# Two row factors and a variance moved from VectorE to ScalarE, and the low part of an inverse scale taken from PSUM, in a quantised feed-forward

## The edit

ScalarE makes `f1_slot` after it has rounded y, `f2_slot` after it has rounded the hidden rows, and `var` after it has normalised the hidden rows. VectorE writes the inverse scale into three groups of columns of `pack`, now in full float32, and after the transpose subtracts ScalarE's rounded copy from PSUM in the rows of the third group (`inverse_low`). The first product waits for that subtraction. The diff leaves out the renamed semaphores and the memset of `pack` without its bitcast.

```diff
--- before.py
+++ after.py
...
@@ -2212,7 +2212,7 @@
     var, r12 = (ph.sb(n, [P, TB]) for n in ("var", "r12"))
     y = ph.sb("y", [P, 2, TB, D])
     amax, step1, qs = (ph.sb(n, [P, TB]) for n in ("amax", "step1", "qs"))
-    pack, invT = ph.sb("pack", [P, P], F32R), ph.sb("invT", [P, P], F32R)
+    pack, invT = ph.sb("pack", [P, P]), ph.sb("invT", [P, P], F32R)
     qT = ph.sb("qT", [P, BLK], BF16)
     f1_slot, f2_slot = ph.sb("f1_slot", [P, 2, TB]), ph.sb("f2_slot", [P, 2, TB])
     act_out, u = ph.sb("act_out", [P, TB, H1]), ph.sb("u", [P, 2, TB, H1])
...
@@ -2304,11 +2304,11 @@
         def _(pe):
             def turn(i, p):
                 pe.wait_ge(round_done, i + 1)
-                pe.wait_ge(inv_lo_done, i + 1)
+                pe.wait_ge(pack_in_done, i + 1)
                 after(pe, invT_done, i)
                 for t in range(TB):
                     pe.transpose(turned_q[:, bass.ts(t, P)], low_half(y[:, p, t, :]), ident16[:, :])
-                pe.transpose(turned_inv, pack[:, :].bitcast(F32), res.ident[:, :]).then_inc(qT_ps, 1)
+                pe.transpose(turned_inv, pack[:, :], res.ident[:, :]).then_inc(qT_ps, 1)
 
             def first(s):
                 pe.wait_ge(invT_done, s + 1)
...
@@ -2365,12 +2365,18 @@
                 for t in range(TB):
                     op = act.activation(y[:, p, t, :], y[:, p, t, :], ACT.Copy, bias=MAGIC16, scale=qs[:, t:t + 1])
                 op.then_inc(round_done, 1)
+                act.activation(f1_slot[:, p, :], step1[:, :], ACT.Copy, scale=wmean[:, 0:1]).then_inc(f1_done, 1)
+
+            def variance(i):
+
+                act.wait_ge(moments_done, i + 1)
+                act.activation(var[:, :], moments[:, :, 1], ACT.Copy, bias=EPS * EPS, scale=1.0 + EPS).then_inc(var_done, 1)
 
             def turned(i):
                 act.wait_ge(qT_ps, i + 1)
                 after(act, m_ps, i * TB)
                 act.activation(qT[:, :], turned_q, ACT.Copy, bias=-HALF16).then_inc(qT_done, 1)
-                act.activation(invT[:, :], turned_inv, ACT.Copy).then_inc(invT_done, 1)
+                act.activation(invT[:, :], turned_inv, ACT.Copy).then_inc(invT_hi_done, 1)
 
             def gelu(s, p, which):
                 act.wait_ge(f1_done, s + 1)
...
@@ -2384,6 +2390,8 @@
                 act.wait_ge(hqs_done, s + 1)
                 for t in range(TB):
                     act.activation(u[:, p, t, :], u[:, p, t, :], ACT.Copy, bias=MAGIC16, scale=qs_h[:, t:t + 1]).then_inc(hround_done, 1)
+                after(act, sum_done, s - 1)
+                act.activation(f2_slot[:, p, :], step_h[:, :], ACT.Copy, scale=wmean[:, 1:2]).then_inc(f2_done, 1)
 
             def turned_hidden(s):
                 for k in range(2):
...
@@ -2408,12 +2416,17 @@
                 if n >= 2:
                     turned_hidden(s - 2)
                 normalise(s, p)
+                if n + 3 < NB:
+                    variance(s + 3)
                 if n >= 1:
                     quantise_hidden(s - 1, 1 - p)
 
+            variance(0)
             quantise(0, 0)
             turned(0)
-            run_pairs(act, step, NB)
+            variance(1)
+            variance(2)
+            run_pairs(act, step, NB, last=4)
             turned_hidden(NB - 2)
             quantise_hidden(NB - 1, 1)
             turned_hidden(NB - 1)
...
@@ -2440,9 +2453,6 @@
                 for t in range(TB):
                     op = dve.bn_aggr(moments[:, t, :], stats[:, t, :])
                 op.then_inc(moments_done, 1)
-                dve.wait_ge(moments_done, i + 1)
-                after(dve, r12_done, i)
-                dve.tensor_scalar(var[:, :], moments[:, :, 1], 1.0 + EPS, EPS * EPS, ALU.mult, ALU.add).then_inc(var_done, 1)
 
             def normalise(i, p):
                 dve.wait_ge(r12_done, i + 1)
...
@@ -2456,19 +2466,21 @@
                 dve.wait_ge(affine_done, i + 1)
                 dve.tensor_reduce(amax[:, :], y[:, p, :, :], AX_X, ALU.max, apply_absolute_value=True).then_inc(amax_done, 1)
                 dve.wait_ge(amax_done, i + 1)
+                after(dve, f1_done, i)
                 dve.tensor_scalar(step1[:, :], amax[:, :], EPS, 1.0 / 127.0, ALU.max, ALU.mult).then_inc(step_done, 1)
                 dve.wait_ge(step_done, i + 1)
                 after(dve, round_done, i)
                 dve.reciprocal(qs[:, :], step1[:, :]).then_inc(qs_done, 1)
-                after(dve, gelu_done, (i - 1) * TB)
-                dve.tensor_scalar(f1_slot[:, p, :], step1[:, :], wmean[:, 0:1], None, ALU.mult).then_inc(f1_done, 1)
                 dve.wait_ge(qs_done, i + 1)
                 after(dve, qT_ps, i)
-                dve.tensor_scalar(pack[:, 0:64].rearrange("p (g n) -> p g n", g=2)[:, :, 0:TB], qs[:, :].unsqueeze(1).to_broadcast([P, 2, TB]),
-                                  wscale[:, 0:1], None, ALU.mult).then_inc(inv_hi_done, 1)
-                dve.wait_ge(inv_hi_done, i + 1)
-                dve.scalar_tensor_tensor(out=pack[:, 64:64 + TB], in0=qs[:, :], scalar=wscale[:, 0:1], in1=pack[:, 0:TB].bitcast(F32),
-                                         op0=ALU.mult, op1=ALU.subtract).then_inc(inv_lo_done, 1)
+                dve.tensor_scalar(pack[:, 0:96].rearrange("p (g n) -> p g n", g=3)[:, :, 0:TB], qs[:, :].unsqueeze(1).to_broadcast([P, 3, TB]),
+                                  wscale[:, 0:1], None, ALU.mult).then_inc(pack_in_done, 1)
+
+            def inverse_low(i):
+
+                dve.wait_ge(invT_hi_done, i + 1)
+                low = slice(64, 96)
+                dve.tensor_tensor(invT[low, :], turned_inv[low, :], invT[low, :].bitcast(F32), ALU.subtract).then_inc(invT_done, 1)
 
             def hidden_stats(s, t):
                 dve.wait_ge(gelu_done, s * TB + t + 1)
...
@@ -2497,12 +2509,11 @@
                 dve.wait_ge(u_done, s * TB + TB)
                 dve.tensor_reduce(amax_h[:, :], u[:, p, :, :], AX_X, ALU.max, apply_absolute_value=True).then_inc(hamax_done, 1)
                 dve.wait_ge(hamax_done, s + 1)
+                after(dve, f2_done, s)
                 dve.tensor_scalar(step_h[:, :], amax_h[:, :], EPS, 1.0 / 127.0, ALU.max, ALU.mult).then_inc(hstep_done, 1)
                 dve.wait_ge(hstep_done, s + 1)
                 after(dve, hround_done, s * TB)
                 dve.reciprocal(qs_h[:, :], step_h[:, :]).then_inc(hqs_done, 1)
-                after(dve, sum_done, s - 1)
-                dve.tensor_scalar(f2_slot[:, p, :], step_h[:, :], wmean[:, 1:2], None, ALU.mult).then_inc(f2_done, 1)
 
             def residual(s, p):
                 dve.wait_ge(o_ps, s + 1)
...
@@ -2523,6 +2534,8 @@
                 for t in range(TB):
                     hidden_stats(s, t)
                 hidden_moments(s)
+                if n + 1 < NB:
+                    inverse_low(s + 1)
                 if n + 2 < NB:
                     normalise(s + 2, p)
                 if n + 3 < NB:
...
@@ -2555,6 +2568,7 @@
                 normalise(i, i)
                 if i == 0:
                     quantise_scales(0, 0)
+                    inverse_low(0)
             statistics(2)
             run_pairs(dve, step, NB, last=4)
             hidden_scales(NB - 1, 1)
```

More of the change, by code:

```diff
@@ L2231, in phase_quantised_ffn @@
              "stats_done", "moments_done", "var_done", "r12_done", "y_done", "scaled_done", "affine_done",
-             "amax_done", "step_done", "qs_done", "f1_done", "inv_hi_done", "inv_lo_done", "round_done", "qT_ps", "qT_done", "invT_done",
+             "amax_done", "step_done", "qs_done", "f1_done", "pack_in_done", "invT_hi_done", "round_done", "qT_ps", "qT_done", "invT_done",
              "m_ps", "gelu_done", "hstats_done", "hmoments_done", "hvar_done", "hrstd_done", "shift_done", "norm_done",
@@ L2237, in phase_quantised_ffn @@
      stats_done, moments_done, var_done, r12_done, y_done, scaled_done, affine_done,
-     amax_done, step_done, qs_done, f1_done, inv_hi_done, inv_lo_done, round_done, qT_ps, qT_done, invT_done,
+     amax_done, step_done, qs_done, f1_done, pack_in_done, invT_hi_done, round_done, qT_ps, qT_done, invT_done,
      m_ps, gelu_done, hstats_done, hmoments_done, hvar_done, hrstd_done, shift_done, norm_done,
@@ L2536, in _ @@
             dve.memset(ones[:, :], 1.0).then_inc(ones_done, 1)
-            dve.memset(pack[:, :].bitcast(F32), 0.0).then_inc(pack_done, 1)
+            dve.memset(pack[:, :], 0.0).then_inc(pack_done, 1)
             dve.tensor_copy(ident16[:, :], res.ident[:, :]).then_inc(ident16_done, 1)
```

## The program it belongs to

```python
def act_quant_fake(x):
    scale = 127.0 / jnp.clip(jnp.max(jnp.abs(x), axis=-1, keepdims=True), EPS, None)
    return jnp.clip(jnp.round(x * scale), -128.0, 127.0) / scale

def weight_quant_fake(w):
    scale = 1.0 / jnp.clip(jnp.mean(jnp.abs(w)), EPS, None)
    return jnp.clip(jnp.round(w * scale), -1.0, 1.0) / scale

def bitlinear(x, w, b):
    dqx = x + jax.lax.stop_gradient(act_quant_fake(x) - x)
    dqw = w + jax.lax.stop_gradient(weight_quant_fake(w) - w)
    return jnp.einsum('btd,hd->bth', dqx, dqw) + b

# the fourth phase; x is the residual, 8192 rows of 128; the hidden rows have 512
h = layernorm(_layernorm(x), ln1_w, ln1_b)
h = bitlinear(h, w1, b1)
h = jax.nn.gelu(h, approximate=False)
h = layernorm(h, ln2_w, ln2_b)
x = x + bitlinear(h, w2, b2)
```

## Where the time went without the edit

| what | value |
|---|---|
| median of 3 runs | 2064.88 us |
| profiled execution, its time | 2065.3 us |
| profiled execution, its span | 2063.0 us |
| whole span: PE, DVE, ACT, POOL busy | 1458.5, 1384.4, 769.6, 765.4 us |
| 1190 to 1220 us (steady part of the phase): PE, DVE, ACT, POOL busy | 15.82, 28.52, 22.68, 27.00 of 30 us |
| the same stretch: granted TensorE clock | 0.61 |

### Its profile

How to read it: one execution, slowest core, us unless ns; L and a number is a source line. 1 busy time by engine, 2 the same in 40 slices (tenths; PEclk the granted TensorE clock), 3 DMA queues, 4 the chain that set the end, 5 groups by cost and what they waited for, 6 DMA issues and landing times. The chain is left out here.

```text
span 2063.0 us, 36979 instructions
## 1 busy us (share of the span) xinstructions
PE 1458.5 (71%) x9237; PEld 1184.7 (57%) x9247; DVE 1384.4 (67%) x4771; ACT 769.6 (37%) x1928; POOL 765.4 (37%) x788
## 2 busy tenths in 40 slices
PE   5999788886999999256645455387344884776665
PEld 4888577776999999144432333266343663454433
DVE  4888688865555555155558999778686453775675
ACT  3777533322333333011116777554221221232222
POOL 1222066662000000677618988511475003650000
PEclk9999899998999999577765656589555997786566
DMA  5111011112111111222210000022211222331000
GB/s 208 41 41 36 16 38 41 39 43 59 55 52 53 53 51 51 59 64 64 58 36 0 1 0 0 11 82 72 103 37 51 66 68 62 96 95 34 20 28 28
DMA packets 98535, 103.83 MB, mean 50 GB/s; under 512 B 13925, under 2 KB 74359, under 8 KB 97561
## 3 DMA queue, kind: packets, MB, share of 16 engines
q1 hardware_dynamic: 84112, 69.43, 10.9%
q0 software_dynamic: 12288, 25.19, 4.1%
q10 hardware_dynamic: 2056, 8.34, 1.0%
HBM read 69.48 MB, written 33.42 MB: 50 GB/s over the span
## 5 line engine op out<-in xcount | busy, mean ns | idle before, releaser
L1913 DVE TENSOR_TENSOR i_hid<-i_silu,i_bank_u 128x512 f32<-128x512 f32 x140 | 96.3, 688 | 150.9 <-ACT i_silu L1875 150.9
L1291 POOL DMA_INDIRECT routed_rows_in<-f_xhat,f_row_slot x128 | 124.5, 973 | 63.1 <-issue 35.7
L1367 POOL DMA_INDIRECT b_gathered_y<-routed_rows_out,b_row_slot x128 | 124.9, 976 | 48.8 <-issue 35.6
L1849 PE MATMUL i_bank_y<-down_sb,i_hid 128*128 x1120 | 136.3, 275 | 0.0
L1875 ACT ACTIVATE i_silu<-i_bank_g 128x512 f32<-128x512 f32 x140 | 83.7, 598 | 139.3 <-PE i_bank_u L1838 139.3
L1361 POOL COPY b_row_slot<-routed_row 128x8 int32<-128x8 int32 (+1 forms) x16 | 3.0, 185 | 347.1 <-POOLq L2678 347.1
L1849 PEld LDWEIGHTS i_bank_y<-down_sb,i_hid 128*128 128x128 f32 x1120 | 130.5, 192 | 0.0
L1838 PE MATMUL i_bank_g<-i_x_hi,i_mine 128*128 128x256 f32 x560 | 114.2, 296 | 2.5 <-DVE i_x_lo L1901 2.5
L1838 PE MATMUL i_bank_u<-i_x_hi,i_mine 128*128 128x256 f32 x560 | 107.1, 284 | 0.0
L1542 ACT ACTIVATE f_silu<-f_bank_g 128x512 f32<-128x512 f32 x64 | 38.3, 598 | 142.5 <-PE f_bank_u L1481 142.5
L1838 PEld LDWEIGHTS i_bank_g<-i_x_hi,i_mine 128*128 128x128 f32 x560 | 86.9, 192 | 3.5 <-DVE i_x_lo L1901 3.1
(11 more groups left out here) (408 smaller groups left out, 4682.7 us busy)
## 6 DMA issues: line engine op xcount, KB each, us to landing
i_rows<-routed_rows_in SPq DMA_DIRECT2D x70, 128.0 KB, 2.1
routed_rows_out<-i_result SPq DMA_DIRECT2D x70, 128.0 KB, 1.8
j_rows<-routed_rows_in SPq DMA_DIRECT2D x72, 64.0 KB, 1.8
routed_rows_out<-j_result SPq DMA_DIRECT2D x72, 64.0 KB, 1.6
x_sb<-in_x SPq DMA_DIRECT2D x16, 256.0 KB, 2.7
a_ctxT<-in_ctxT SPq DMA_DIRECT2D x16, 256.0 KB, 2.7
b_ctxT<-in_ctxT SPq DMA_DIRECT2D x16, 256.0 KB, 2.8
c_ctxT<-in_ctxT SPq DMA_DIRECT2D x16, 256.0 KB, 2.7
```

The lines of the kernel that those rows point to most:

```text
L1291: pool.indirect_dma_start(out=self.r.rows_in, out_offset=bass.IndirectOffsetOnAxis(ap=index, axis=0), in_=xhat[:, p, t, :], in_offset=None ...
L1367: pool.indirect_dma_start(out=self.y[:, q, c, t, :], out_offset=None, in_=self.r.rows_out, in_offset=bass.IndirectOffsetOnAxis(ap=index, a ...
L1849: op = pe.matmul(bank_y[p][:, bass.ts(a, D)], hid[:, p, c // 2, c % 2, bass.ts(a, P)], down[:, bass.ds(e, 1), c, :].rearrange("p a d -> p ...
L1913: dve.tensor_tensor(hid[:, p, k, :, :], silu[:, k, :, :], bank_u[k][:, :].rearrange("p (a n) -> p a n", a=2), ALU.mult)\
```

## Timing with the edit

Run time stayed within half a per cent, up by 0.46%.

| | before | after |
|---|---|---|
| median | 2064.31 us | 2072.45 us |
| ratio, 95% interval | | 1.0046 (1.0031 to 1.0061) |
| profiled span | 2063.0 us | 2070.6 us |
| first sum of the weights to the first variance of the next phase | 1063.61 to 1338.38, 274.77 us | 1063.93 to 1346.40, 282.47 us |
| one steady block | 15.10 us | 15.60 us |

The kernel became 0.46% slower, and the phase with the change is 7.7 us longer, about what the whole span is (7.6 us). A steady block is taken from the hidden shift of one block to that of another: before from 1135.88 to 1271.77, nine blocks, after from 1156.53 to 1281.35, eight.

A forecast was written before the change was run, and what follows sets the result against it. VectorE was taken to bound the steady block, GpSimd second at 13.6 us: 15.1 - 1.0 - 0.96 + 0.6 + 0.2 = 13.9 us. Thirteen or so blocks give 15 us, the start loses 3, net 12: 2053 us (2045 to 2062).

The forecast's parts named there:

- VectorE bounds the block, and GpSimd stretches its small operations: Steady block of 15.09 us: VectorE busy 28.52 of 30 us sets it; beside GpSimd, operations of about 0.2 us average 933 ns.
- The one pass that the prediction named, at 1203.77: GpSimd pass, called a multiply, with which VectorE's low-part operation of 1.00 us, started at 1203.88, was said to end.
- Two operations gone ahead of the hidden statistics gain 1.0 us, the first variance 0.96 us: In VectorE's loop: removing operations of 0.93 and 1.00 us returns 1.0 us, limited by the last GELU; the variance leaves whole.
- a wait read at 1115.47: VectorE's last two statistics waiting 1.03 us for the last GELU, cited for why not all the removed time returns.
- Three ScalarE operations cost 0.6 us: Operations added to ScalarE in the loop, about 0.2 us each (206 ns for the same shape), 0.6 us per block.
- The subtraction costs 0.2 us: One subtraction added on VectorE in the loop, estimated at 0.2 us per block.
- Thirteen or so steady blocks, and a start that loses some 3 us: Quantised phase: steady blocks give 15 us; block 0's subtraction delays VectorE's statistics of block 1; net 12 us.
- The way to the other side: Freed VectorE time becomes waiting for GELU; 0.4 us more per block and slower start, 2074 us; slower by over 0.3%: 0.05.

## Afterwards

### Why the prediction was wrong

The forecast was 2053 us (2045 to 2062), faster by 12 us, from a block of 13.9 us instead of 15.1. Measured: 2072.45 us against 2064.31, ratio 1.0046 (1.0031 to 1.0061), and a block of 15.60 us.

**The main cause is that VectorE's time came back as waits for GpSimd's long elementwise operations, on two other operations of the loop.** The change put its subtraction (0.29 us) between the hidden variance and the normalising of y. That pushed the normalising out of the 1.1 us in which GpSimd computes a power, into GpSimd's next multiply: 1.97 us instead of 1.12, all of the difference in the last of its four operations (1199 ns, the others 342 to 346). And it took the first variance away from VectorE. That operation had taken 1.03 us, up to the end of a GpSimd add, and had let the shift of the hidden layer norm slip in right behind it. Without it the shift met GpSimd's multiply of y and took 1.08 us instead of 0.15. The two waits are 1.78 us a block. With nothing changed but the place of the subtraction, behind the normalising instead of ahead of it, the kernel took 2060.32 us and a block 14.50 us, 12.1 us below the full change (11.9 us by the length of the phase), as fast as the kernel before or a little faster (ratio 0.9989, 0.9979 to 1.0000). With the shift replaced by a reciprocal of one input, which leaves the mean in the hidden rows, it took 2061.87 us and a block 14.67 us, the normalising still at 1.98 us. With both factors and the first variance back on VectorE, and only the low part taken from PSUM, the variance took 0.97 us and the shift 0.15 us again.

The steps of the prediction in turn:

- *VectorE bounds the block, and GpSimd stretches its small operations.* Right, and it was not carried through. The prediction took the stretch for a property of the operations that were removed. In these traces it belongs to the place in time: a small `tensor_scalar` or two-input operation of VectorE on SBUF that starts while GpSimd is in a multiply or an add ends with it. (The one pass that the prediction named, at 1203.77, is GpSimd's add and not a multiply; nothing hangs on it.) With only the three ScalarE moves the freed wait went to the next operation in line (the high part of the inverse scale, 0.92 us instead of 0.22), the block was 15.00 us where it had been 15.10, and the kernel took 2062.9 us (ratio 1.0013, 1.0003 to 1.0023).
- *Two operations gone ahead of the hidden statistics gain 1.0 us, the first variance 0.96 us.* In their own place both held: 1.12 and 1.06 us between the two traces, the last statistics waiting 0.90 us for GELU. The 1.0 us leaned on a wait read at 1115.47, in one of the first blocks; in the steady block before (at 1204.80) the statistics waited for nothing, so that this size came out is in part luck. And what the variance gave, the shift took back.
- *Three ScalarE operations cost 0.6 us.* 0.48 us appeared in the loop (0.29 + 0.19); they take 189, 282 and 288 ns each. They are a cost, and not the cause: with all of them kept on ScalarE and the subtraction put behind the normalising the block was 14.50 us, and with all of them on VectorE and the subtraction kept it was 16.10 us (2076.07 us in all), longer than the 15.60 us with them on ScalarE.
- *The subtraction costs 0.2 us.* This is the step that failed. The operation took 0.29 us, but from the hidden variance to the end of the normalising the loop grew by 1.29 us: the term left out what the operation pushes back behind it.
- *The sum had no term for the shift.* It had been read as an operation of 0.15 us, and that failed too: 0.92 us more from the start of the shift to ScalarE's start. These two misses, 1.09 and 0.92 us, less 0.12 + 0.10 + 0.12 us by which the other terms came out better, are 1.67 us, and they turn the forecast of -1.16 us a block into the measured +0.51.
- *Thirteen or so steady blocks, and a start that loses some 3 us.* Right in kind. From the first sum of weights to the end of the first shift it is 31.44 us before and 33.73 after, 2.3 us more; with the three ScalarE moves and no subtraction 31.34. From there to the end of the last shift it is 5.2 us more and behind it 0.2, which makes the 7.7 us of the phase. Only nine blocks before ran at 15.10 us, not thirteen.
- *The way to the other side* was named as waiting for GELU with a longer ScalarE chain, 2074 us. That the time came close is luck, for the mechanism was another: VectorE waited for GELU 0.90 us a block, which kept the gain at 1.12 us but did not turn it round, and GELU itself never waited for its matmuls (idle 0.0 us before it).

The Trainium skill, page "SBUF — State Buffer", section "SBUF: two separate sides", states a rule by which such waits arise: GpSimd and VectorE share one port pair as an exclusive lock, wanted on VectorE's side by an operation in a two-port mode or with two SBUF inputs (the latter against a GpSimd operation that reads SBUF), and the later one blocks for the whole instruction of the other. The traces agree for the multiplies and adds: the shift with two SBUF inputs took 1.08 us, a one-input reciprocal in its place 0.15 us. They do not for the power: the normalising, which a multiply held up (1.97 us), took 1.12 us beside a power of 1.02 us, and the measurement decides. The page "Perfetto Trace Analysis", section "Optimizing Scalar/DVE Operations", says that moving work to ScalarE may make sense when VectorE is saturated. Here that was worth nothing by itself (ratio 1.0013), as the waits moved on to the neighbours.

What stays open: why the power lets VectorE's normalising through. Four operations took 1.11 us beside a power of 1.02 us in the kernel with the subtraction moved, as they do with GpSimd idle at the start of the phase (1.12 us). How long GpSimd really holds anything within a power is not shown by these traces.

### What to carry to other kernels

When GpSimd runs long elementwise passes back to back, read the small VectorE operations with GpSimd's start and end times beside them: one of four columns that takes 0.9 us, where it takes 0.2 us with GpSimd idle, is most likely a wait to the end of GpSimd's pass, and deleting it may hand the wait to the next such operation. Before a change, slide the VectorE operations in the loop along GpSimd's timeline and ask which ones leave a quiet window; a 0.29 us operation ahead of what had to fit into one made the block 1.1 us longer here than the same operation behind it (15.60 against 14.50 us). Put new work into the loop behind what must fit into the window, or give an operation at a bad place a form that the trace shows running beside GpSimd: here the reciprocal (0.15 us) and the operations reading PSUM (1.13 us for four of 128 columns, as without GpSimd) did, while one-input `tensor_scalar` operations from SBUF did not.

### What the runs showed of the hardware that was not expected

- A run of operations is held in part: of the four normalising operations, three took 342 to 346 ns, and only the fourth, starting at 1232.1 as GpSimd's multiply did (1232.10), took 1199 ns and ended with it (1233.27 against 1233.19).
- The blocks can settle into a rhythm of several steps. With the ScalarE moves alone the shifts lay alternately 14.81 and 15.22 us apart (1208.50, 1223.31, 1238.53); with the subtraction moved they lay 14.58, 14.18, 14.87 and 14.46 us apart in turn (1196.02, 1210.60, 1224.78, 1239.65, 1254.11). A period read from one pair of blocks would be off by 0.2 to 0.4 us.
- Four-column operations of ScalarE cost 189 ns with immediate scale and 282 to 288 ns with a column of factors as scale.
